# Turning the first phase's tokens and chunks 4 to 7 on TensorE, and the D term on GpSimd

## The diff under test

The four pairs of phase 0 are turned by TensorE (`xin_turn`, eight transposes each, into PSUM) and copied out by ScalarE (`xin_copy`). Chunks 4 to 7 are turned by TensorE into the bank SUMS, as chunks 1 and 3 were, and copied by `xt_copy`. The DMA transposes of these are gone; the rest of the pairs and chunks keep theirs. Nine filler products stand before the first pair instead of thirteen. The diagonal matrix is gone: GpSimd multiplies the normalised tokens `za` by D and adds them to x (`skip_add`), `za` has two buffers, and VectorE's addition of the projected result waits for it. The calls of the first phase are ordered anew.

```diff
@@ SyncE
-            turn_in(0)
-            xn_turn_dma(4)
-            rows_write(4)
-            turn_in(1)
-            xn_turn_dma(5)
...
-            turn_in(3)
+            for c in range(4, 8):
+                rows_write(c)
@@ GpSimd
+            def skip_add(a):
+
+                pool.wait_ge(att_in, 6 * 16)
+                pool.wait_ge(z_ready, a + 1)
+                if a > 0:
+                    pool.wait_ge(skipped, a)
+                chain.link(nc.gpsimd.tensor_tensor(zd[:, :, :], za[:, a % 2, :, :], d_row[:, :].unsqueeze(1).broadcast_to([P, CT, C]), ALU.mult))
+                xs = x[:, tiles_of(a), :]
+                nc.gpsimd.tensor_tensor(xs, xs, zd[:, :, :], ALU.add).then_inc(skipped, 1)
...
             fetch(17, 1)
+            skip_add(5)
             rstd_of_att(6)
@@ ScalarE
+            def xin_copy(k):
+
+                for i, (bank, batches) in enumerate(parts_of(k)):
+                    blocks, n = slice(2 * batches.start, 2 * batches.stop), len(batches) * P
+                    act.wait_ge(xin_ready, parts_turned(k) - len(parts_of(k)) + i + 1)
+                    nc.scalar.copy(xin[:, k, blocks, :], ps[:, bank, 0:n].bitcast(FP16).rearrange("p (b s) -> p b s", s=P)
+                                   ).then_inc(xin_copied, 1)
@@ VectorE
             def att_norm(a):
                 dve.wait_ge(att_rstd, a + 1)
-                if a > 0:
-                    dve.wait_ge(zt_ready, a)
+                if a > 1:
+                    dve.wait_ge(zt_ready, a - 1)
+                    dve.wait_ge(skipped, a - 1)
...
-                nc.vector.tensor_tensor(d_mat[:, :], ident[:, :], d_row[:, :], ALU.mult)
...
             def att_add(a):
                 dve.wait_ge(v_ready, a + 1)
+                dve.wait_ge(skipped, a + 1)
@@ TensorE
+            def xin_turn(k):
+
+                hold(tokens_in[k], 16 * GB)
+                turn_bank_free()
+                if k == 0:
+                    hold(xt_copied, 4)
+                for bank, batches in parts_of(k):
+                    dst = ps[:, bank, :].bitcast(FP16)
+                    for i, b in enumerate(batches):
+                        for part in range(2):
+                            lo = (2 * i + part) * P
+                            last = nc.tensor.transpose(dst[:, lo:lo + P], fetched[:, k, b, part * C:(part + 1) * C], ident16[:, :])
+                    last.then_inc(xin_ready, 1)
+                asked["xin"] = parts_turned(k)
...
-                    nc.tensor.matmul(dst, hseq[:, rows], c_mat[:, :], start=True, stop=False)
-                    last = nc.tensor.matmul(dst, zt[:, a % 2, rows], d_mat[:, :], start=False, stop=True)
+                    last = nc.tensor.matmul(dst, hseq[:, rows], c_mat[:, :], start=True, stop=True)
...
-                for _ in range(13):
+                for _ in range(9):
                     nc.tensor.matmul(ps[:, 0, :], ident16[:, :], iota[:, 0:512], start=True, stop=True)
...
             busy_until_first()
+            xin_turn(0)
 
             up(0, 0)
...
             down(0, 1)
+            xn_turn(4)
             down(1, 0)
+            xin_turn(1)
             down(1, 1)
             scores(4)
+
+            up(2, 0)
             turn_y(0)
-
-            up(2, 0)
             up(2, 1)
+            xn_turn(5)
```

More of the change, by code:

```diff
@@ L115, in macaron_kernel @@
         d_row = sb("d_row", [P, C])
-        d_mat = sb("d_mat", [P, C])
         b_in = sb("b_in", [P, 1])
@@ L152, in macaron_kernel @@
         xt = sb("xt", [P, 2, CT, 2, P], FP16)
-        za = sb("za", [P, CT, C])
+        za = sb("za", [P, 2, CT, C])
+        zd = sb("zd", [P, CT, C])
         zt = sb("zt", [P, 2, CT * P])
@@ L222, in macaron_kernel @@
         in_turned = [sem(f"in_turned{k}") for k in range(RING)]
+        xin_ready, xin_copied = sem("xin_ready"), sem("xin_copied")
         up_done, gelu_done = sem("up_done"), sem("gelu_done")
@@ L227, in macaron_kernel @@
         att_var, att_rstd, z_ready = sem("att_var"), sem("att_rstd"), sem("z_ready")
-        zt_ready, zt_copied, u_ready, bt_ready = sem("zt_ready"), sem("zt_copied"), sem("u_ready"), sem("bt_ready")
+        skipped, zt_ready, zt_copied, u_ready, bt_ready = sem("skipped"), sem("zt_ready"), sem("zt_copied"), sem("u_ready"), sem("bt_ready")
         hseq_ready, v_ready, v_added = sem("hseq_ready"), sem("v_ready"), sem("v_added")
@@ L256, in turned_uses, with parts_turned, parts_of @@
         def turned_uses(c):
-            return (c - 4) // 2 + 1
+            return (c - 8) // 2 + 1
+        def parts_turned(k):
+            return k + 2
+        def parts_of(k):
+            return [(TURN, range(2)), (SUMS, range(2, GB))] if k == 0 else [(TURN, range(GB))]
         block = ctx.enter_context(nc.Block())
@@ L286, in turn_in @@
                 sp.wait_ge(tokens_in[k % RING], 16 * GB * (k // RING + 1))
-                if k >= RING:
-                    sp.wait_ge(up_done, 2 * (k - RING) + 2)
+                sp.wait_ge(up_done, 2 * (k - RING) + 2)
                 sp.dma_start_transpose(out=xin[:, k % RING, :, :],
@@ L413, in fetch @@
                 pool.wait_ge(rows_out[p], 2 * 16)
-                if k >= RING:
-                    pool.wait_ge(in_turned[k % RING], 16 * (k // RING))
+                if k >= 2 * RING:
+                    pool.wait_ge(in_turned[k % RING], 16 * (k // RING - 1))
+                elif k >= RING:
+                    pool.wait_ge(xin_ready, parts_turned(k - RING))
                 nc.gpsimd.indirect_dma_start(out=fetched[:, k % RING, b, :], out_offset=None, in_=rows_d[p],
@@ L435, in _ @@
             fetch(1, 1)
-            ffn_rstd(5)
             fetch(1, 2)
             fetch(1, 3)
+            ffn_rstd(5)
             fetch(2, 0)
             fetch(2, 1)
+            ffn_rstd(6)
             fetch(2, 2)
-            ffn_rstd(6)
             fetch(2, 3)
@@ L482, in _ @@
             fetch(11, 3)
+            skip_add(0)
             fetch(12, 0)
             fetch(12, 1)
+            skip_add(1)
             fetch(12, 2)
@@ L493, in _ @@
             fetch(14, 1)
+            skip_add(2)
             fetch(14, 2)
@@ L500, in _ @@
             fetch(15, 1)
+            skip_add(3)
             fetch(15, 2)
@@ L506, in _ @@
             rstd_of_att(5)
+            skip_add(4)
             fetch(16, 0)
@@ L519, in _ @@
             rstd_of_att(7)
+            skip_add(6)
             fetch(18, 2)
@@ L523, in _ @@
             fetch(19, 0)
+            skip_add(7)
             fetch(19, 1)
@@ L610, in xn_high_cast @@
                 wait_normed(act.wait_ge, c)
-                if c >= 8:
+                if c >= 12:
                     act.wait_ge(xt_turned[c % 2], 16 * turned_uses(c - 4))
@@ L622, in xt_copy @@
                     act.wait_ge(scored, c - 1)
-                bank = SUMS if c in (1, 3) else TURN
+                bank = SUMS if c in (1, 3, 4, 5, 6, 7) else TURN
                 nc.scalar.copy(xt[:, c % 2, :, :, :],
                                ps[:, bank, :].bitcast(FP16).rearrange("p (t s c) -> p t s c", t=CT, s=2)).then_inc(xt_copied, 1)
+            def xin_copy(k):
[4 more added lines that the diff above has]
+                                   ).then_inc(xin_copied, 1)
             def zt_copy(a):
@@ L629, in zt_copy @@
                 if a > 1:
-                    act.wait_ge(v_ready, a - 1)
+                    act.wait_ge(u_ready, a - 1)
                 nc.scalar.copy(zt[:, a % 2, :], att_ps).then_inc(zt_copied, 1)
@@ L705, in _ @@
             tables(ACT.Gelu)
+            xin_copy(0)
             xn_high_cast(4)
             gelu(0)
+            gelu(1)
             xn_high_cast(5)
-            gelu(1)
+            xt_copy(4)
+            xin_copy(1)
             y_copy(0)
+            gelu(2)
+            xt_copy(5)
             xn_high_cast(6)
-            gelu(2)
+            gelu(3)
             y_high_copy(0)
             xn_high_cast(7)
-            gelu(3)
+            xin_copy(2)
+            xt_copy(6)
             y_copy(1)
+            xt_copy(7)
             gelu(4)
             gelu(5)
+            xin_copy(3)
+            y_high_copy(1)
             softmax_exp(1)
-            y_high_copy(1)
+            gelu(6)
             y_copy(2)
-            gelu(6)
             gelu(7)
@@ L1000, in att_norm @@
                 dve.wait_ge(att_rstd, a + 1)
-                if a > 0:
-                    dve.wait_ge(zt_ready, a)
-                normalise(tiles_of(a), mv_a[:, a % 2], rstd_a[:, a % 2, :], za).then_inc(z_ready, 1)
+                if a > 1:
+                    dve.wait_ge(zt_ready, a - 1)
+                    dve.wait_ge(skipped, a - 1)
+                normalise(tiles_of(a), mv_a[:, a % 2], rstd_a[:, a % 2, :], za[:, a % 2]).then_inc(z_ready, 1)
             def att_constants():
@@ L1229, in _ @@
             xn_low_part(7)
+            y_weigh(1)
             y_low_part(0)
@@ L1234, in _ @@
             build(2)
-            y_weigh(1)
             build(3)
@@ L1435, in hold @@
```

(40 more changed lines are left out.)

## The computation

```python
def _L0_attn_ref(x, W_in, b_in, log_A, B_vec, C, D):
    u = jnp.einsum('btd,de->bte', x, W_in) + b_in
    A = -jnp.exp(log_A)
    b = u * B_vec
    a = jnp.broadcast_to(A, b.shape)
    # h[t] = a * h[t-1] + b[t], by an associative scan
    y = jnp.einsum('bts,sd->btd', h_seq, C)
    return y + x * D
def _L0_ffn_ref(x, gate_w, w1, w2):        # 8 experts, 64 tokens each
    probs = _softmax(jnp.einsum('BTC,CE->BTE', x, gate_w))
    top_p, top_idx = jax.lax.top_k(jnp.transpose(probs, (0, 2, 1)), cap)
    xin = jnp.take_along_axis(x[:, None, :, :], top_idx[..., None], axis=2)
    h = gelu(jnp.einsum('BElC,ECH->BElH', xin, w1))
    y = jnp.einsum('BElH,EHC->BElC', h, w2) * top_p[..., None]
    return jnp.zeros((B, T, C), x.dtype).at[b_idx, top_idx].add(y)
x = x + 0.5 * _L0_ffn_ref(_layernorm(x), gate_w, w1, w2)
x = x + _L0_attn_ref(_layernorm(x), W_in, b_in, log_A, B_vec, C, D)
x = x + 0.5 * _L0_ffn_ref(_layernorm(x), gate_w, w1, w2)
```

## The kernel as it stood

| | |
|---|---|
| runs without profile | 341.06, 341.14, 343.47 us |
| profiled execution: time, span | 343.89 us, 341.9 us |
| TensorE (PE) busy | 287.8 us, 84% |
| VectorE (DVE) busy | 220.8 us, 65% |
| GpSimd (POOL) busy | 177.4 us, 52% |
| ScalarE (ACT) busy | 158.8 us, 46% |
| share of the chain that ended last | PE 73%, DVE 13%, DMA 6%, ACT 3%, issue 2% |

### Its profile

One profiled execution on the slowest core, in us unless ns is written; L12 is line 12 of the kernel. 1 busy time (PEld: TensorE's weight loads), 2 busy tenths in 40 slices (PEclk: granted clock), 3 DMA queues, 4 the chain that ended last, 5 costly groups with the idle time before them and its releaser, 6 DMA issues.

```text
span 341.9 us, 6516 instructions
## 1 busy us (share of the span) xinstructions
PE 287.8 (84%) x2351; PEld 242.8 (71%) x2351; DVE 220.8 (65%) x809; ACT 158.8 (46%) x205; POOL 177.4 (52%) x181
## 2 busy tenths in 40 slices
PE   0331068878999999999998788999999999999995
PEld 0231027757888888888887577888888888888884
DVE  4759997438756897778479898788498470111213
ACT  3575604534553362454655313545863163365051
POOL 3700588776007877852011068887634787781140
PEclk9999999969999999999999999999999999999999
DMA  7984038975202436354500013498710354641022
GB/s 212 333 217 121 23 64 193 162 156 115 33 1 58 97 73 107 70 111 105 125 2 2 0 40 81 91 189 176 137 33 18 85 133 99 148 100 41 2 61 61
DMA packets 70495, 33.13 MB, mean 97 GB/s; under 512 B 49600, under 2 KB 66368, under 8 KB 70464
## 3 DMA queue, kind: packets, MB, share of 16 engines
q1 hardware_dynamic: 66368, 24.33, 32.0%
q0 software_dynamic: 4096, 8.40, 10.7%
HBM read 14.88 MB, written 6.29 MB: 62 GB/s over the span
## 4 chain that ended last, share of the span: by engine, by line
PE 73%; DVE 13%; DMA 6%; ACT 3%; issue 2%; SPq 1%; POOL 0%; DVEq 0%; ACTq 0%
PE ps L1528 31%; PE ps L1513 23%; PE ps L1546 7%; PE ps L1536 4%; DMA xt<-xn 2%; PE ps L1584 2%; DMA x<-in_L_attn_x_dram 2%; PE ps L1594 2%; PE ps L1595 2%; DVE zf L948 2%; DVE w1s L1116 1%; DMA xin<-fetched 1%; DVE idx L1068 1%; ACT yt L662 1%; DVE stats L937 1%
## 5 line engine op out<-in xcount | busy, mean ns | idle before, releaser
L416 POOL DMA_INDIRECT fetched<-rows,places x128 | 128.7, 1005 | 95.7 <-DVE places L1099 61.5
L1528 PE MATMUL ps<-hf,w2f 128*128 128x256 f32 x512 | 132.0, 386 | 2.5 <-ACT yt L662 1.4
L653 ACT ACTIVATE hf<-ps,gelu_scale 128x1024 f32<-128x1024 f32 x64 | 71.1, 1113 | 78.4 <-PE ps L1513 62.8
L1513 PE MATMUL ps<-xin,w1s 128*128 128x256 f16 x768 | 102.3, 274 | 3.5 <-DMA xin<-fetched 3.5
L1528 PEld LDWEIGHTS ps<-hf,w2f 128*128 128x128 f32 x512 | 89.7, 192 | 13.7 <-ACT hf L653 2.2
L1513 PEld LDWEIGHTS ps<-xin,w1s 128*128 128x128 f16 x768 | 74.3, 98 | 23.4 <-DMA xin<-fetched 4.2
L1125 DVE TENSOR_TENSOR yf<-ps,top_s 128x512 f32<-128x512 f32 x32 | 22.0, 689 | 41.2 <-PE ps L1536 38.0
L662 ACT ACTIVATE yt<-ps,wide_scale 128x512 f32<-128x512 f32 x32 | 21.9, 684 | 33.5 <-PE ps L1528 33.5
L1546 PEld LDWEIGHTS ps<-ys,onehot 128*128 128x128 f16 x512 | 30.9, 98 | 4.2 <-issue 1.4
L1546 PE MATMUL ps<-ys,onehot 128*128 128x128 f16 x512 | 33.4, 219 | 0.2 <-DVE ys L1132 0.2
L1109 DVE TENSOR_SCALAR onehot<-iota,idx_s 128x256 f16<-128x256 f16 x128 | 29.9, 313 | 5.0 <-PE ps L1546 4.9
(11 more groups left out here) (109 smaller groups left out, 273.1 us busy)
## 6 DMA issues: line engine op xcount, KB each, us to landing
rows<-xn SPq DMA_DIRECT2D x16, 256.0 KB, 3.4
w1f<-in_L_ffn_w_dram SPq DMA_DIRECT2D x2, 1024.0 KB, 10.3
fetched<-rows,places POOLq DMA_INDIRECT x128
x<-in_L_attn_x_dram SPq DMA_DIRECT2D x3, 512.0 KB, 7.1
out_dram<-x SPq DMA_DIRECT2D x3, 512.0 KB
x<-in_L_attn_x_dram SPq DMA_DIRECT2D x2, 256.0 KB, 3.0
xin<-fetched SPq DMA_TRANSPOSE x32, 3.5
out_dram<-x SPq DMA_DIRECT2D x2, 256.0 KB
```

The source lines that it names most:

```text
L416: nc.gpsimd.indirect_dma_start(out=fetched[:, k % RING, b, :], out_offset=None, in_=rows_d[p], in_offset=bass.IndirectOffsetOnAxis(ap=plac ...
L653: nc.scalar.activation(hf[:, n % BUFS, :], ps[:, lo:lo + 2, :].rearrange("p a s -> p (a s)"), ACT.Gelu, scale=gelu_scale[:, :]).then_inc(g ...
L1513: last = nc.tensor.matmul(ps[:, 2 * (n % 2) + j, m * SLOTS:(m + 1) * SLOTS], w1s[:, a, e, k4 * P:(k4 + 1) * P], xin[:, n // 2 % RING, :, e ...
L1528: last = nc.tensor.matmul(dst, w2f[:, e, k4, :], hf[:, n % BUFS, slots], start=(k4 == 0), stop=(k4 == HC - 1))
```

## Timing with the edit

New time over old: 1.046, so slower.

The changed kernel takes 357.72 us (median of 4, 356.98 to 361.04), the kernel before 342.31 us in the same comparison. The ratio is 1.046 (95% interval 1.041 to 1.051): slower by 4.6%, where 3% faster had been forecast. One of the four runs of the kernel before, 346.84 us, was a slow one and does not count in the ratio. The profiled execution of the changed kernel took 357.0 us, its span is 355.2 us; it is 13.1 us above that of the kernel before (343.89 us), while the medians are 15.4 us apart.

The account below looks back on a forecast made before the run. TensorE was taken to bound the kernel almost everywhere (84% busy), held by DMA transposes in the first phase. From 341 us, 4 us for the first phase and 6 us for the D term gave 331 us, range 324 to 337.5 us.

Parts of the forecast that it names:

- it had room: GpSimd, 52% busy: takes two operations of about 1.16 us for each of eight chunks, 18.6 us, most fetches running ahead.
- The sum is 341 - 4 - 6 = 331 us: Whole kernel: 341 us less about 4 us in the first phase and 6 us of output projection gives 331 us.
- the 4 us of the first phase: First phase: 8.7 us of DMA waits and slow clock go, 64 transposes cost 3.6, 1 taken off: about 4 us.
- the last gap: First phase: TensorE's 2.29 us DMA wait, after which the clock reads 0.65 for 6 us, costing 2.1 us.
- The 6 us of the D term on TensorE: Output projections: half the products go, 0.93 us each, 7.4 us over eight chunks; second-layer routing absorbs some, leaving 6 us.
- The case against: GpSimd's additions among fetches of pairs 16 to 19 delay tokens and VectorE; about 345 us, slower by over 1%: 0.04.
- The other half of that case: TensorE: each of the eight new turns holds it about 1 us for ScalarE's copy.

## Review

### Why the prediction was wrong

**The main cause: GpSimd was already full where the D term was put.** The change gives it a multiplication and an addition for each of eight chunks, 1.28 and 1.27 us, and its busy time grows by 200.1 - 177.4 = 22.7 us. The forecast said that, busy for 52% of the span, it had room. That share is an average over a span with stretches in which it has nothing to do (61.5 us of waits for the places to fetch from, the longest 21.3 us). Where the chunks are handled it has none. In the kernel before, one fetch follows another there:

```profile
128.53 0.95 POOL L416 DMA_INDIRECT fetched<-rows,places  x1 [0.30 <-issue]
129.79 0.95 POOL L416 DMA_INDIRECT fetched<-rows,places  x1 [0.30 <-issue]
131.04 0.95 POOL L416 DMA_INDIRECT fetched<-rows,places  x1 [0.30 <-issue]
...
133.56 0.95 POOL L416 DMA_INDIRECT fetched<-rows,places  x1 [0.30 <-issue]
134.53 1.05 POOL L407 TENSOR_TENSOR rstd_a<-var_eps_a,half_neg 128x4 f32<-128x4 f32 x1
```

A fetch takes 0.95 us busy and 0.30 us of issue, so 1.25 us of its queue, and there is no other gap; from 120 to 150 us it was busy 24.56 of 30 us, and the issue times fill the rest. The proof is a pair of runs of the changed kernel without the D term: with 20 tiny powers of GpSimd in its place, which the other engines wait for as they did for the D term and which add 22.9 us to its busy time, the kernel took 356.91 us, and with neither powers nor waits 338.05 us, so these cost 18.9 us. The change itself took 357.72 us.

**How it reaches TensorE.** VectorE and TensorE run in order and wait for small results of GpSimd. In the changed kernel GpSimd's reciprocal root for the norm of state-space chunk 2 came at 136.59 us, VectorE waited 5.09 us for it, and TensorE waited 4.90 us for the PSUM bank that VectorE's addition frees. This is only the first thing that is late. With five of these roots moved ahead in GpSimd's order that gap was gone and the kernel took 358.96 us, since VectorE then waited 7.60 us for the next root; with nine moved ahead it took 359.18 us, since tokens and DMA transposes were late. In neither order did the time fall, so it is not the place of the roots alone; that it is the amount of work, whatever the order, fits both runs, but only these two orders were measured.

**"The sum is 341 - 4 - 6 = 331 us": the 4 us of the first phase, turned on TensorE instead of by DMA.** Right in their place, in the profiled executions: TensorE turned the results of pair 6 at 114.1 us, not 118.2, 4.1 us earlier, and the clock kept 1.00 where it had read 0.65. But they did not reach the end. With the first phase changed and the D term left on TensorE the kernel took 341.68 us against 341.92. In its profiled execution the lead was 3.5 us up to the second layer's routing; there the granted clock fell to the lower level of 1.2 GHz for about 6 us, which that of the kernel before had been spared, and 2.1 us were gone; the rest went by 245 us. A fall of the clock does not come in every execution, though: where the mean granted clock was 1.000, the kernel before took 340.39 us and this one 339.74 and 339.77 us, so without it the first-phase part was worth about 0.6 us. Much of the 4.1 us thus seems to be clock that the kernel before loses in some executions only. The forecast counted that fall as coming each time, and after the last gap; in the trace it begins at 69.4 us, before that gap ends at 71.1 us. It let the routing absorb some of the D term's gain, but carried the first phase's gain through it unreduced.

**The 6 us of the D term on TensorE.** The products that go were sized well: from a projection's start to the next product took 0.97 us in place of 1.86. With both parts and no D term at all the kernel took 338.05 us, 3.9 us under the kernel before, where 10 had been summed. This bounds what a free place for the D term would have brought.

**The case against was named and mis-sized.** "The additions stand in GpSimd's order between the fetches of pairs 16 to 19, wait there for normalised tokens and delay the tokens, VectorE waits for the additions", for about 345 us, and slower by over 1% was given 4%. That the additions hold up GpSimd's later work was right. That they wait for tokens was not: from 120 to 155 us and from 205 to 255 us GpSimd stood for 0.2 us beside its issue times. What came late first was the roots, not the tokens or the additions. And it was seen in only one of its two stretches: four of the eight chunks lie among the fetches of pairs 12 to 15 (120 to 155 us), where about 7 us were lost, and about 9 us went between 200 and 255 us. Its price was in the rows: eight times 2.3 us, counted as free. The D term on GpSimd alone made the kernel 362.46 us. The other half of that case, 1 us for each of the eight new turns of TensorE, did not show: a turn and its ScalarE copy took 0.6 and 1.0 us (1.06 and 1.07 us for the first), and TensorE's only wait for a copied turn that stands out was 0.74 us, before its first product.

**The clock.** After TensorE's waits of 4.90 and 4.58 us, at 136 and 228 us, the granted clock read 0.83 in the stretches of 140 to 150 and 230 to 240 us, where the kernel before has 1.00. This part of the loss comes with the gaps: with no D term at all, and without them, it read 1.00 from 120 to 150 us and from 230 to 240 us. It read 0.83 from 200 to 220 us too, after shorter waits. Over the span the mean granted clock is 0.981 in the changed kernel and 0.990 in the kernel before.

### What to carry to other kernels

Before work is put on an engine because its share is low, look at that engine in the very stretch where the work will stand, and count the issue time between its instructions as taken. An engine that fetches and makes small results for others can be the bottleneck without being named in the chain that ended last; a test is to give it the same time in work that does nothing. If moving its instructions only moves the gap, less work for it is the first remedy to try.

### What was not expected of the hardware

While GpSimd multiplied or added 128x512 fp32 elements in SBUF, some VectorE operations stood until it had ended. VectorE's timeline of the changed kernel:

```profile
119.79 2.82 DVE L982 TENSOR_SCALAR za<-x,mv_a,rstd_a 128x128 f32<-128x128 f32 x4
122.53 0.68 DVE L1167 TENSOR_TENSOR ys<-yf,ys 128x512 f16<-128x512 f32 x1
123.13 2.29 DVE L1053 TENSOR_TENSOR_SCAN hseq<-decay,bt 128x256 f32<-128x256 f32 x2
...
127.69 0.87 DVE L971 BATCH_NORM_STATS2 stats_a<-x 128x6 f32<-128x128 f32 x4
...
129.01 1.17 DVE L978 TENSOR_SCALAR var_eps_a<-mv_a 128x4 f32<-128x4 f32 x1
130.09 1.26 DVE L1053 TENSOR_TENSOR_SCAN hseq<-decay,bt 128x256 f32<-128x256 f32 x2
```

Four scalings take 1.1 to 1.3 us otherwise, two scans 1.26 and the tiny `var_eps_a` 0.17; each of the slow ones overlaps an operation of GpSimd. It goes both ways, as GpSimd's own addition, beside VectorE's addition for `ys` and the first scan, took 2.28 us and not 1.27. The statistics at 127.69 us, the maximum searches and the reads from PSUM kept their times. The Trainium skill, SBUF — State Buffer, section "Who interferes with whom", has it that GpSimd and VectorE share a port pair as an exclusive lock, taken by scalings in a two-port mode and, against a GpSimd operation that reads SBUF, by operations with two SBUF inputs, and that whoever comes first has it for the whole instruction; by that rule the trace agrees for the scalings and the scan. It differs for GpSimd's powers on 128x4 elements, which read SBUF too: 1.05 us each, they held nothing, and four scalings that ran beside one for 0.94 us took 1.11 us.

Costly as it looks, the holding did not set the time: without it, and with GpSimd's queue as long, the kernel took 356.91 us against 357.72. VectorE stood still for the roots anyway. Why the granted clock fell at the second layer's routing in one profiled execution and not in another with the same chain of short waits stays open.
